# A reordered prologue in an attention and channel-mix kernel: a product in two halves, projections by passes, mixes by chunk

## What was changed

Only the prologue (up to the keys of sequence 0) is reordered, with three exceptions that touch the loop, named last.

- The product m is made in two halves in two banks; each half is split by itself. The first t is made by passes over both outputs (high-high, then x_lo, then m_lo), each waiting for its own operand.
- The rows of q are shifted on VectorE, of k on ScalarE, of v on GpSimd (before, all on VectorE). The three biases are transposed together, ahead of the weights. VectorE normalises three tiles of sequence 0 and two of sequence 1 (before two and none); ScalarE the rest.
- On TensorE, v of sequence 0 stands ahead of the transposes of r, and those of vf stand behind the second transposes of x, ahead of the keys. The warm-up matmuls behind the first weight transposes go from 4 to 2.
- On VectorE the low parts of kf, r, vf move: kf behind the first maximum, r and vf behind all maxima of sequence 0; the low half of v comes in two pieces; mixk is made ahead of mixr, chunk by chunk, and ScalarE and GpSimd split it chunk by chunk.
- In the loop, `x_first` is copied in `weigh_previous` and no longer ahead of `x_hi`; the thresholds on `mixk_lo_ready` are one higher; the first transposes of the probabilities also wait for all low weights.

```diff
-    KEEP_WARM = 4
+    KEEP_WARM = 2
...
-        W_BANK = {"kf": 6, "m": 5, "v": 7, "r": 6, "vf": 7}
+        W_BANK = {"kf": 6, "m": None, "v": 7, "r": 7, "vf": 6}
         W_AT = {n: i + 1 for i, n in enumerate(W_BANK)}
+        W_LO_AT = {"m": 1, "v": 2, "kf": 3, "r": 4, "vf": 5}
+        m_ready, m_hi_ready, m_lo_ready = sem("m_ready"), sem("m_hi_ready"), sem("m_lo_ready")
+        M_BANK = (5, 2)
...
+            def transpose_biases():
+                for n in QKV:
                     pe.wait_ge(b_loaded[n], 16)
-                at = NC * QKV[names[0]]
-                k = NC * len(names)
-                nc.tensor.transpose(psum[:, BIAS_BANK, at:at + k], rows[:, :], ident[0:k, 0:k]).then_inc(bias_ready, 1)
-            pe.wait_ge(zeroed, 1)
+                nc.tensor.transpose(psum[:, BIAS_BANK, 0:3 * NC], bias_rows[:, :], ident[0:3 * NC, 0:3 * NC]).then_inc(bias_ready, 1)
+            pe.wait_ge(warm_zeroed, 1)
             stay_warm(WARM_UP)
             pe.wait_ge(consts_ready, 5)
-            transpose_bias(("q", "k"), rows_qk)
+            transpose_biases()
...
-                    last = nc.tensor.matmul(psum[:, W_BANK["m"], c * D:(c + 1) * D], features(raw["k"][:, o, :])[:, c],
+                    last = nc.tensor.matmul(psum[:, M_BANK[c], 0:D], features(raw["k"][:, o, :])[:, c],
                                             features(raw["q"][:, o, :]), start=(o == 0), stop=(o == NC - 1))
                 if c == 0:
+                    last.then_inc(m_ready, 1)
                     transpose_x(0)
-                    transpose_bias(("v",), rows_v)
             last.then_inc(w_ready, 1)
             pe.wait_ge(w_shifted["v"], 2)
             transpose_w("v")
+            pe.wait_ge(shift_ready, 2)
+            def t_pass(c, w, m, start, stop):
+                for d in range(NC):
+                    last = nc.tensor.matmul(psum[:, T_BANK[d], :], w["m"][:, c, d * P:(d + 1) * P], m[:, c, :], start=start, stop=stop)
+                    if stop:
+                        last.then_inc(t_ready, 1)
+            for c in range(NC):
+                if c == 0:
+                    pe.wait_ge(m_hi_ready, 1)
+                else:
+                    pe.wait_ge(w_hi_ready, W_AT["m"])
+                pe.wait_ge(x_hi_ready, c + 1)
+                t_pass(c, w_hi, x_hi, c == 0, False)
+            for c in range(NC):
+                pe.wait_ge(x_lo_ready, c + 1)
+                t_pass(c, w_hi, x_lo, False, False)
+            for c in range(NC):
+                if c == 0:
+                    pe.wait_ge(m_lo_ready, 1)
+                else:
+                    pe.wait_ge(w_lo_ready, W_LO_AT["m"])
+                t_pass(c, w_lo, x_hi, False, c == NC - 1)
+            pe.wait_ge(w_lo_ready, W_LO_AT["v"])
+            project_v(0)
             pe.wait_ge(w_loaded["r"], 16)
-            pe.wait_ge(w_lo_ready, W_AT["kf"])
             transpose_w("r")
-            pe.wait_ge(w_lo_ready, W_AT["m"])
-            pe.wait_ge(shift_ready, 2)
-            project_t(0)
-            pe.wait_ge(w_lo_ready, W_AT["v"])
-            pe.wait_ge(w_loaded["vf"], 16)
-            transpose_w("vf")
-            project_v(0)
...
             def keys(b):
-                pe.wait_ge(mixk_lo_ready, b + 1)
+                pe.wait_ge(mixk_lo_ready, b + 2)
...
             scores(0)
             transpose_x(1)
+            pe.wait_ge(w_lo_ready, W_LO_AT["kf"])
+            pe.wait_ge(w_loaded["vf"], 16)
+            transpose_w("vf")
...
             def upper_x_chunk(b, c):
-                nc.scalar.activation(x_first[:, c, :], psum[:, XT_BANK[c], 0:P], ACT.Copy, bias=UNIT)
                 nc.scalar.activation(x_hi[:, c, :], psum[:, XT_BANK[c], :], ACT.Copy, bias=UNIT).then_inc(x_hi_ready, 1)
             def weigh_previous(b, c):
                 sc.wait_ge(mixr_ready, b)
                 sc.wait_ge(x_lo_ready, 2 * b + c + 1)
+                nc.scalar.activation(x_first[:, c, :], psum[:, XT_BANK[c], 0:P], ACT.Copy, bias=UNIT)
...
-            normalise(0, (2, 3))
+            sc.wait_ge(shift_ready, 1)
+            for o in range(NC):
+                nc.scalar.activation(raw["k"][:, o, :], raw["k"][:, o, :], ACT.Identity,
+                                     bias=shift[:, QKV["k"], o:o + 1]).then_inc(w_shifted["k"], 1)
+            normalise(0, (3,))
             upper_w("kf")
+            sc.wait_ge(m_ready, 1)
+            nc.scalar.activation(w_hi["m"][:, 0, :], psum[:, M_BANK[0], 0:D], ACT.Copy, scale=W_SCALE["m"]).then_inc(m_hi_ready, 1)
             upper_x(0)
             for c in range(NC):
                 upper_x_chunk(0, c)
-            upper_w("m")
+            sc.wait_ge(w_ready, W_AT["m"])
+            nc.scalar.activation(w_hi["m"][:, 1, :], psum[:, M_BANK[1], 0:D], ACT.Copy, scale=W_SCALE["m"]).then_inc(w_hi_ready, 1)
             upper_w("v")
             sc.wait_ge(mu_left_ready, 2)
+            weigh_previous(0, 0)
+            upper_t(0)
+            weigh_previous(0, 1)
+            upper_v(0, (0,))
             for c in range(NC):
-                weigh_previous(0, c)
-            upper_t(0)
-            upper_w("r")
-            upper_w("vf")
-            upper_v(0, (0,))
-            upper_mix(0, mixk, mixk_hi, mixk_ready, mixk_hi_ready, key_ready)
+                sc.wait_ge(mixk_first_ready, c + 1)
+                nc.scalar.activation(mixk_hi[:, c, :], mixk[:, c, :], ACT.Copy).then_inc(mixk_first_hi_ready, 1)
+            normalise(1, (2, 3))
...
-            exps(0)
+            exps(0, (0,))
+            upper_w("r")
+            exps(0, (1,))
+            upper_w("vf")
+            exps(0, (2, 3))
...
+            def first_mixk(c):
+                dv.wait_ge(prev_ready, c + 1)
+                nc.vector.scalar_tensor_tensor(out=mixk[:, c, :], in0=psum[:, XT_BANK[c], :], scalar=mu["k"][:, c:c + 1],
+                                               in1=prevk[:, c, :], op0=ALU.mult, op1=ALU.add).then_inc(mixk_first_ready, 1)
+            def first_mixr(c):
+                r = nc.vector.scalar_tensor_tensor(out=mixr[:, c, :], in0=psum[:, XT_BANK[c], :], scalar=mu["r"][:, c:c + 1],
+                                                   in1=prevr[:, c, :], op0=ALU.mult, op1=ALU.add)
+                if c == NC - 1:
+                    r.then_inc(mixr_ready, 1)
...
-                dv.wait_ge(bias_ready, at)
+                dv.wait_ge(bias_ready, 1)
                 dv.wait_ge(mean_ready, at)
                 nc.vector.scalar_tensor_tensor(out=shift[:, these, :], in0=bias_of(names), scalar=UNIT,
                                                in1=neg_mean_w[:, these, :], op0=ALU.mult, op1=ALU.add).then_inc(shift_ready, 1)
                 dv.wait_ge(shift_ready, at)
-                for n in names:
-                    for o in range(NC):
-                        nc.vector.tensor_scalar(raw[n][:, o, :], raw[n][:, o, :], shift[:, QKV[n], o:o + 1],
-                                                UNIT if n == "q" else 1.0, ALU.add, ALU.mult).then_inc(w_shifted[n], 1)
+            def shift_rows(n):
+                for o in range(NC):
+                    nc.vector.tensor_scalar(raw[n][:, o, :], raw[n][:, o, :], shift[:, QKV[n], o:o + 1],
+                                            UNIT if n == "q" else 1.0, ALU.add, ALU.mult).then_inc(w_shifted[n], 1)
+            nc.vector.memset(probs[:, 0:2 * P], 0.0).then_inc(warm_zeroed, 1)
             statistics(0)
+            dv.wait_ge(total_ready, 2 * NC)
             prepare(("q", "k"), 1)
+            shift_rows("q")
             dv.wait_ge(rstd_ready, 1)
-            for t in range(2):
+            for t in range(3):
                 nc.vector.tensor_scalar(xn[:, t, :], x_all[:, 0, t, :], mv[:, t, 0:1], rstd[:, t:t + 1],
                                         ALU.subtract, ALU.mult).then_inc(xn_ready, 1)
+            dv.wait_ge(total_ready, 3 * NC)
             prepare(("v",), 2)
-            lower_w("kf")
+            dv.wait_ge(m_hi_ready, 1)
+            nc.vector.scalar_tensor_tensor(out=w_lo["m"][:, 0, :], in0=psum[:, M_BANK[0], 0:D], scalar=W_SCALE["m"],
+                                           in1=f32(w_hi["m"][:, 0, :]), op0=ALU.mult, op1=ALU.subtract).then_inc(m_lo_ready, 1)
+            for c in range(NC):
+                lower_x(0, c)
             dv.wait_ge(mu_loaded, 32)
             for n in ("k", "r"):
                 nc.vector.tensor_scalar(mu_left[n][:, :], mu[n][:, :], -1.0, 1.0, ALU.mult, ALU.add).then_inc(mu_left_ready, 1)
+            dv.wait_ge(w_hi_ready, W_AT["m"])
+            nc.vector.scalar_tensor_tensor(out=w_lo["m"][:, 1, :], in0=psum[:, M_BANK[1], 0:D], scalar=W_SCALE["m"],
+                                           in1=f32(w_hi["m"][:, 1, :]), op0=ALU.mult, op1=ALU.subtract).then_inc(w_lo_ready, 1)
+            lower_w("v")
+            statistics(1)
+            lower_t(0)
+            first_mixk(0)
+            lower_v(0, (0,))
+            first_mixk(1)
+            dv.wait_ge(rstd_ready, 2)
```

(117 more changed lines are left out.)

## What the kernel has to compute

```python
xn = layernorm(x)                                  # x: (16, 512, 256)
k, q, v = xn @ Wk.T + bk, xn @ Wq.T + bq, xn @ Wv.T + bv
attn = softmax(where(causal, q @ k.T * 256 ** -0.5, -inf)) @ v
prev = xn shifted by one token, zeros first
xr = mu_r * xn + (1 - mu_r) * prev
xk = mu_k * xn + (1 - mu_k) * prev
ffn = sigmoid(xr @ W_r.T) * (square(relu(xk @ W_k.T)) @ W_v.T)
return x + attn + ffn
```

## Baseline

| what | before |
|---|---|
| median of 3 runs | 359.27 us (358.60 to 359.57) |
| the profiled execution: its own time / span in the trace | 359.44 us / 357.7 us |
| TensorE (PE) busy | 352.3 us, 99% of the span |
| VectorE (DVE) busy | 307.3 us, 86% |
| ScalarE (ACT) busy | 270.1 us, 76% |
| GpSimd (POOL) busy | 209.2 us, 58% |
| chain that ended last, by engine | PE 92%, DVE 5%, POOL 1%, issue 1% |
| granted clock of PE | 1.00 throughout |
| PE idle ahead of the first t product / ahead of the first scores | 1.1 us / 0.2 us |
| first t product starts / first scores / first keys | 16.08 / 22.50 / 27.09 us |

### One profiled run, no edit

One profiled execution on the slowest core, in us unless ns is written; L12 is line 12 of the kernel. 1 busy time (PEld: TensorE's weight loads), 2 busy tenths in 40 slices (PEclk: granted clock), 3 DMA queues, 4 the chain that ended last, 5 costly groups with the idle time before them and its releaser, 6 DMA issues.

```text
span 357.7 us, 7106 instructions
## 1 busy us (share of the span) xinstructions
PE 352.3 (99%) x2446; PEld 329.9 (92%) x2446; DVE 307.3 (86%) x673; ACT 270.1 (76%) x608; POOL 209.2 (58%) x174
## 2 busy tenths in 40 slices
PE   8899999999999999999999999999999999999996
PEld 6788999999999999999999999999999999999996
DVE  3798989899898989989898998989899898687855
ACT  4799779596877959687795968779596886958650
POOL 5045928386582848648284864828476482747551
PEclk9999999999999999999999999999999999999999
DMA  8514656584664668575565755656673644746003
GB/s 264 166 43 123 149 154 176 179 186 126 153 190 134 176 190 175 137 160 161 160 176 183 167 143 135 182 166 172 188 154 98 146 147 127 174 130 135 0 2 117
DMA packets 130291, 53.15 MB, mean 149 GB/s; under 512 B 108618, under 2 KB 126544, under 8 KB 130256
## 3 DMA queue, kind: packets, MB, share of 16 engines
q1 hardware_dynamic: 129552, 52.18, 55.3%
q10 hardware_dynamic: 544, 0.52, 0.4%
q0 software_dynamic: 160, 0.01, 0.0%
HBM read 27.14 MB, written 25.56 MB: 147 GB/s over the span
## 4 chain that ended last, share of the span: by engine, by line
PE 92%; DVE 5%; POOL 1%; issue 1%; ACT 0%; DVEq 0%; POOLq 0%
PE psum L285 29%; PE psum L287 29%; PE psum L286 29%; PE psum L335 2%; PE psum L388 2%; DVE stats L623 1%; POOL act_lo L862 1%; DVE x_lo L643 1%; DVE neg_max L723 1%; DVE mixk L650 0%; DVE mixr L654 0%; DVE v_lo L669 0%; DVE t_lo L663 0%; PE psum L412 0%; POOL act L858 0%
## 5 line engine op out<-in xcount | busy, mean ns | idle before, releaser
L847 POOL TENSOR_TENSOR x_all<-x_all,gate 128x512 f32<-128x512 f32 x30 | 38.6, 1306 | 94.2 <-DVE x_all L741 94.2
L574 ACT ACTIVATE probs<-psum,neg_max 128x512 f32<-128x512 f32 (+1 forms) x64 | 33.5, 526 | 36.5 <-DVE neg_max L723 36.5
L829 POOL TENSOR_TENSOR mixk_lo<-mixk,mixk_hi 128x1024 fp32r<-128x1024 f32 x16 | 38.5, 2404 | 20.5 <-ACT mixk_hi L526 20.5
L285 PE MATMUL psum<-v_hi,pT_hi 128*128 128x256 f32 x160 | 45.6, 285 | 0.0
L286 PE MATMUL psum<-v_lo,pT_hi 128*128 128x256 f32 x160 | 44.3, 277 | 0.0
L287 PE MATMUL psum<-v_hi,pT_lo 128*128 128x256 f32 x160 | 44.3, 277 | 0.0
L862 POOL TENSOR_TENSOR act_lo<-act,act_hi 128x512 fp32r<-128x512 f32 x31 | 39.6, 1297 | 0.0
L829 POOL TENSOR_TENSOR mixr_lo<-mixr,mixr_hi 128x1024 fp32r<-128x1024 f32 x16 | 38.3, 2395 | 1.0 <-ACT mixr_hi L526 1.0
L285 PE MATMUL psum<-w_hi_vf,act_hi 128*128 128x256 f32 x128 | 36.1, 282 | 0.1
L858 POOL TENSOR_TENSOR act<-relu 128x512 f32<-128x512 f32 x32 | 32.7, 1041 | 5.8 <-ACT relu L581 5.8
L285 PE MATMUL psum<-w_hi_r,mixr_hi 128*128 128x256 f32 x128 | 36.1, 282 | 0.0
(11 more groups left out here) (117 smaller groups left out, 1258.6 us busy)
## 6 DMA issues: line engine op xcount, KB each, us to landing
prob_rows<-probs SPq DMA_DIRECT2D x15, 640.0 KB, 2.9
raw_w<-prob_rows SPq DMA_DIRECT2D x60, 160.0 KB, 4.3
x_all<-in_L_attn_x SPq DMA_DIRECT2D x15, 512.0 KB, 4.6
out<-x_all SPq DMA_DIRECT2D x15, 512.0 KB, 4.3
xn_rows<-xn SPq DMA_DIRECT2D x14, 512.0 KB, 2.6
raw_qk<-xn_rows SPq DMA_DIRECT2D x56, 128.0 KB, 3.3
x_all<-in_L_attn_x SPq DMA_DIRECT2D x2, 256.0 KB, 3.8
out<-x_all SPq DMA_DIRECT2D x4, 128.0 KB, 1.7
```

The source lines that it names most:

```text
L285: nc.tensor.matmul(dst, s_hi, m_hi, start=(n == 0), stop=False)
L574: nc.scalar.activation(probs[:, PROB_AT[i]:PROB_AT[i] + (i + 1) * P], score_tile(i, (i + 1) * P), ACT.Exp, bias=neg_max[:, i:i + 1], accum ...
L829: nc.gpsimd.tensor_tensor(lo[:, :, :], whole[:, :, :], f32(hi[:, :, :]), ALU.subtract).then_inc(lo_ready, 1)
L847: nc.gpsimd.tensor_tensor(x_all[:, b % SLOTS, two, :], x_all[:, b % SLOTS, two, :], gate[b % 2][:, two, :], ALU.add).then_inc(y_ready, 1)
```

## Timing with the edit

The edit hardly moved the run time (-0.25%).

The kernel after takes 358.00 us in the median of 17 runs (357.80 to 358.38), the kernel before, run beside it, 358.61 us (358.29 to 359.62). The ratio is 0.9975, with a 95% interval of 0.9968 to 0.9982: faster by a quarter of a per cent. The medians differ by 0.61 us and the means by 0.79 us (358.84 and 358.06 us), because 6 of the 17 runs of before lie in an upper group, 359.27 to 359.62 us; two of its first three runs (median 359.27 us) were of that group.

A forecast was written before the change was run, and what follows sets the result against it. TensorE bounds the whole span, but the chain through VectorE, ScalarE and GpSimd's act_lo releases the first channel mix. Last maximum 0.8 us earlier plus 0.2 us from x_first gives about 1.0 us: 358.2 us, between 357.1 and 359.4 us.

The forecast's parts named there:

- this chain over VectorE, ScalarE and GpSimd: Ahead of the first channel mix: its length from rstd through act_lo stays, so the mix starts about 1.0 us earlier.
- head start of TensorE at the first scores: TensorE in the prologue: about 2.4 us gained up to the first scores, t near 13.8 us, most becoming idle time later.
- the last thing in TensorE's way: Kernel before, first channel mix: it starts at 38.52 us, just behind the end of GpSimd's act_lo.
- The sum on VectorE: VectorE's list up to the last maximum: work removed less tiles and waits added leaves that maximum 0.8 us earlier.
- the two added tiles of normalised x: VectorE ahead of the last maximum: two normalised tiles come in and cost 0.65 us.
- the new waits: VectorE ahead of the last maximum: about 0.8 us, for t_hi and for the first v_hi behind ScalarE's second prev.
- The waits that were forecast: TensorE waits near 1 us ahead of the first channel mix and some tenths ahead of the second t.
- The forecast of 1.0 us: Whole kernel: the channel mix starts, and the kernel ends, about 1.0 us earlier, at 358.2 us.

## Looking back

### Why the prediction was right, and which of its steps missed

The main cause: the first channel mix of the loop starts 1.00 us earlier (37.52 against 38.52 us), because the chain that releases it ends earlier, and behind it the two kernels run in step (319.1 and 319.2 us to the end of the span). The prediction named this chain over VectorE, ScalarE and GpSimd (last maxima, exponentials, x_hi, x_lo, statistics, rstd, act, act_lo), the place where it ends and the size. What it did not name is how the chain begins: on TensorE, up to the product m, which starts 0.70 us earlier (9.77 against 10.47 us).

- **More head start of TensorE at the first scores would buy nothing.** The prediction gave TensorE 2.4 us at the first scores and let most of it turn into idle time. It was 3.3 us (19.21 against 22.50 us), so this term was too small by 0.9 us; t started at 13.15 and not near 13.8 us. The excess made no difference. With two extra matmuls ahead of the scores in the kernel after, which pushed them back by 0.68 us, the kernel still took 358.03 us (after: 358.00 us), the keys started at 24.87 us as they had at 24.86 us, and the wait for act_lo was still there. A part of the head start was needed, however: with GpSimd's rstd moved out of the way in the kernel before, TensorE took 15.78 us from the first scores to the first mix, so with scores at 22.50 us the mix could not start ahead of 38.28 us, whatever the chain did (an estimate from these two traces), and it now starts at 37.52 us.
- **The chain over VectorE sets the start.** With two extra additions on VectorE ahead of the last maxima in the kernel after, 1.87 us in the trace, the kernel took 359.87 us, 1.87 us more. TensorE then waited 1.81 us for the exponentials.
- **That act_lo held TensorE back in the kernel before was true only by 0.24 us.** The prediction took act_lo there for the last thing in TensorE's way. With GpSimd's rstd moved behind its squares in that kernel, the first mix came 0.24 us earlier behind the first scores, and the time did not change (ratio 1.0002, 0.9991 to 1.0012). Before, the chain and TensorE's own work ended almost together; in the kernel after, the chain ends 0.51 us later than TensorE.
- **The sum on VectorE came out.** Forecast: last maximum 0.8 us earlier, x_lo 1.0 us earlier. Measured: its start 0.77 us earlier (26.16 against 26.93 us), x_lo 0.94 us, rstd 0.99 us. Two terms in it were off and cancelled: the two added tiles of normalised x took 1.07 us, not 0.65 us, and the new waits were smaller than the 0.8 us forecast, 0.45 us for the first v_hi and next to nothing for t_hi. That they cancelled was luck.
- **A term was left out: the second group of warm-up matmuls.** The prediction priced VectorE's list and said nothing of the two matmuls that are dropped ahead of the product m (four matmuls and 1.89 us before, two and 1.03 us after). In both traces they stand in the chain that ended last. The product m and the transposes of x behind it start 0.70 us earlier; from the start of m to the start of the last maximum it is 16.46 us before and 16.39 us after, and to the first mix 28.05 and 27.75 us. In the kernel before, an earlier m passed on to the mix in full: with seven warm-up matmuls for nine at the start of the program, m stood at 9.97 and the mix at 38.03 us, 28.06 us apart. So most of the 1.00 us may come from this one constant, and what the shorter list on VectorE did was to keep it, through the new waits, as far as the last maximum. The constant alone, in the kernel before, was not tried, so this split is argued and not shown.
- **The waits that were forecast came.** Near 1 us was forecast ahead of the channel mix and some tenths ahead of the second t; the trace has 0.51 us and 0.29 us. The first was put too long, as TensorE waited once more in a place that was not foreseen (0.24 us for the low half of kf ahead of the transposes of vf).
- **VectorE's shorter list needs TensorE's earlier scores.** In the kernel before, the low halves of r and vf moved behind the maxima, alone, took the same time as before (ratio 1.0001, 0.9992 to 1.0010): the last maximum started 4.38 us behind the first scores against 4.43 us, and VectorE waited 0.26 us for TensorE's last scores. So these moves alone win nothing: before, TensorE's last scores of the sequence ended at 26.38 us and VectorE was free for them at 26.48 us; the change moved both.
- **The size: 1.0 us in the traces, 0.6 us in the medians.** The forecast of 1.0 us was taken off 359.27 us, a median of only three runs; over 17 runs the kernel before takes 358.61 us. So the base was 0.66 us too high and the gain 0.4 us too large, and that 358.2 us came within 0.2 us of the measured 358.00 us is partly luck. Its spread is 1.3 us wide and has an upper group near 359.3 us. In the trace of before the nine warm-up matmuls at the start took 6.98 us, and the shift of the weights waited for their end, until 8.27 us; in another trace of the same instructions they took 5.78 us and the shift came at 7.49 us. With seven warm-up matmuls for nine in the kernel before, the upper group was gone (358.28 to 358.83 us in 11 runs). The kernel after has no such group, with nine (357.80 to 358.38 us) or with seven (358.00 us in the median either way). In it the shift of k stands on ScalarE behind the sums of v, and the transposition of the biases waits for all three of them: in the trace with seven warm-up matmuls that DMA wait is 1.0 us. The product m, which needs the shifted rows, starts at 9.46 to 9.77 us in the five traces of the kernel after and its variants, and at 9.70 to 10.47 us in the four of the kernel before and its variants. So the change brings some 0.7 us at m where the warm-up ends late, and only some tenths where it ends early. That split is read from single traces and was not measured by itself, and the two traces with seven warm-up matmuls do not fit it closely: their first mixes are 0.97 us apart, the medians 0.60 us.
- **What stays open.** With rstd behind act on GpSimd in the kernel after, the wait ahead of the first channel mix was gone and the mix started at 36.43 us, 0.63 us ahead of a run of the kernel after with the same start. The median fell by 0.33 us, to 357.67 us, and 7 of 10 runs were faster than each of the 17 of the kernel after (5 of 20 of two variants of it that gained nothing were, too). In the profiled execution, one of the three slower ones (358.05 us), the whole 0.63 us was lost again at the next mix, where TensorE waited 0.6 us behind a DMA of the normalised x. So a second chain ends close behind the first; how often it binds was not measured. Nor was it tried how much the fewer warm-up matmuls ahead of m, the moves of the shift of k and of v, or the copies of x_first bring, each by itself.

The Trainium skill, page "Perfetto Trace Analysis", section "Optimization Strategies", says to optimise the engines that block the critical path when the matmul engine idles on others. The runs agree: extra work cost 1.87 us of 1.87 us on VectorE and nothing on TensorE at the scores, although TensorE is busy 99% of the span; and with rstd moved on GpSimd, which closed a 0.51 us gap of TensorE, the median fell by 0.33 us.

### What to carry to other kernels

In a kernel whose main engine is busy 99% of the time, look for the last moment at which it waited for another engine: what is ahead of that moment is priced by that other chain, which may itself begin on the main engine, and what is behind it is a constant as long as no second chain comes up. Price such a reordering by the whole chain of waits up to there, from its first piece, as here a cut of two warm-up matmuls stood in it; and test it by two doses of extra work, one on each engine, before spending effort on either. Where several edits come at once, try the smallest by itself. And take the spread of the time before into account: here, a start that hangs on the end of a warm-up moved the first scores by 0.78 us between two traces, nearly as much as the gain. Compare the runs themselves and not only two ratios with different runs beside them.

### What the runs showed of the hardware

**TensorE's pace at the start changes at a moment that differs from run to run.** The warm-up records of the kernel before, from 4.2 to 6.6 us (count: shortest/median/longest ns):

```profile
L335 PE MATMUL psum<-probs x7: 617/634/634, 3.8 to 6.4; 128*128 128x256 f32 x7
```

The same stretch in the kernel before with GpSimd's rstd of sequence 2 moved, whose instructions are the same up to there:

```profile
L335 PE MATMUL psum<-probs x12: 379/379/634, 3.8 to 6.5; 128*128 128x256 f32 x12
```

A record takes 634 ns at first and 379 ns later; the step comes at about 6.6 us in the first and 4.3 us in the second. TensorE had been busy since 1.10 us in both. The column of the granted clock shows 1.00 in all of these stretches, so it does not show the step. The Trainium skill, page "TensorE: Matmul & The Clock Gate", section "What's actually happening", has the clock throttled by default and released by activity, between 1.2 and 2.4 GHz. The lengths of the records agree with a change of pace after a busy start, though 634 to 379 ns is less than a factor of two, and the column of the clock shows none.

**An addition of two SBUF operands on VectorE took nearly twice as long beside GpSimd.** This is one instance, in the kernel after with two extra additions on VectorE. The additions (count: shortest/median/longest ns), and then GpSimd's subtraction on the timeline:

```profile
L822 DVE TENSOR_TENSOR spare<-mixr x2: 679/972/1265, 25.4 to 26.6; 128x512 f32<-128x512 f32 x2
```

```profile
23.73 2.39 POOL L907 TENSOR_TENSOR mixr_lo<-mixr,mixr_hi 128x1024 fp32r<-128x1024 f32 x1 [1.33 <-ACT mixr_hi L555]
```

The first started at 25.40 us and took 1265 ns, GpSimd's subtraction ended at 26.12 us, and the second, behind it, took 679 ns. The Trainium skill, page "SBUF — State Buffer", section "SBUF: two separate sides", has VectorE's instructions with two SBUF inputs and GpSimd's share a port pair that one of them holds for its whole instruction. The trace agrees: the first addition ended at 26.67 us, 0.55 us behind GpSimd's end, close to the 0.68 us of an undisturbed one. The kernel's own VectorE work in that stretch has an operand in PSUM (0.68 us for a low half), which is why a dose meant as 1.2 us came out as 1.87 us.

**A row shift took 2.6 times as long on GpSimd.** The addition of a column to 128x256 elements took 0.93 us there, in the kernel after, and 0.35 us on VectorE, in the kernel before. TensorE did not wait for it: in the kernel after the shift of v ended at 12.58 us, and the transposes of v started at 12.64 us, when the matmuls of the second half of the product had been issued.
